# Moving the norms, transposes and QKV projections of all batches into the attention-only first stretch of a fused attention and two-expert block

## The chip, the cores and the metric

One core of a Trainium2 chip. The metric is the time of one execution on the device in microseconds: 2125.48 us is the median of three runs of the kernel before (2123.47 to 2126.18). Lower is better.

## The reference

Four batches of 1024 rows and 1024 columns, fp32. Eight heads of 16 columns; two of three experts for each batch, chosen by the router's scores of the batch's first row.

```python
def attention(x):                       # per batch, xn = layernorm(x)
    qk = (xn @ Wqk.T + bqk)             # 1024 -> 2 x 128, q and k of 8 heads
    v  = (xn @ Wv.T + bv)               # 1024 -> 128
    p  = softmax(q @ k.T) / sqrt(128)   # 8 heads of 1024 x 1024
    return (p @ v) @ Wo.T + bo          # 128 -> 1024
x = x + layernorm(attention(x))
h = layernorm(x)
gate = softmax([h, ratio_of_mean_abs(h)] @ gate_w + gate_b)   # 3 scores a row
j0, j1 = top two experts of row 0; t0, t1 = top two scores of each row, normalised
y = t0 * expert[j0](h) + t1 * expert[j1](h)
    # expert e: f_e(h @ w1[e] + b1[e]) @ w2[e] + b2[e]; f = tanh, gelu, silu
x = x + layernorm(y)
```

## The kernel before, in words

**Numbers.** Matmuls of fp32 data are three fp16 products (`THREE`: high by high, low by high, high by low); a tile is therefore split into a high half, made by ScalarE, and a low half, made by VectorE (`low`, L1129). GpSimd scales and splits the expert weights w1 and w2 in 48 pieces (`split`, L640: three operations a piece), which SyncE loads, and stores to DRAM for later.

**Slots.** The order of all work is written out by slots K. The first stretch has `FIRST` = 149 slots and holds the attention of batch 0 alone (plan `BARE`, L99). After it each batch has 192 slots of expert work: two jobs (experts) of 96 slots, 48 for the first layer and 48 for the second, each slot a third of a group's products, about eight matmuls of 512 columns (`expert_third`, L856). Beside the experts of batch b stands the attention of batch b+1 by the plan `BESIDE` (L103); the experts of the last batch stand alone. Each engine runs through the slots in one fixed order, and within a slot through a fixed list; it waits on semaphores, so a wait in one slot holds up all later ones on that engine.

**Attention of a batch.** For each of 8 row tiles: a load of x by SyncE (`load_x`), statistics on VectorE (`tile_stats`), three operations on one column on GpSimd (`finish_stats`), normalisation, eight transposes on TensorE into a pair of PSUM banks (`front_tile`, L692), high half (`front_high`, L951) and low half (`front_low`, L1147). Then the projections (`qk_unit` L704, `v_unit` L722), whose queries and keys go through DRAM into the row layout of `qa` and `kz` (`store_qk`, `place_qk`). Then 64 units of maxima: two score matmuls into a bank pair (`maxima`, L735), which VectorE reduces (L1174). Transposed, these are subtracted inside the score matmuls: 64 units of scores (`scores`, L760, into one bank pair), exponentials on ScalarE (L984), and after each two the value product (`values`, L778). Last the tail: head outputs, output projection, norm, residual on GpSimd, second norm, transposes, router (`heads_tile` to `sums`).

In the first stretch of this kernel the maxima use two bank pairs in turn (`max_bank`, L345), the second half of the scores two (`score_bank`, L348), and the tail's transposes two (`turn_bank`, L351), since the experts' banks 0 and 1 are free there. In the shared stretches each has one pair. Statistics of the next batch's tiles begin in slots 0 to 26 of a shared stretch, its maxima in slot 38, its scores in slot 78, its heads in slot 114. 31 of the 48 weight pieces are split in the first stretch (`SPLIT_SLOT`, L112), one every 3.4 slots at first; 17 in the first shared stretch.

ScalarE applies the expert's function in `hidden` (L1020, lines 1029 and 1030), under a branch on the expert's number.

## Time and profile before

| | us |
|---|---|
| Median of three runs | 2125.48 (2123.47 to 2126.18) |
| The profiled execution, whole time | 2122.1 |
| Its span, first to last instruction | 2120.1 |
| Busy in the span: TensorE, VectorE, ScalarE, GpSimd | 1956.9, 946.7, 762.8, 485.9 |
| First expert matmul starts at | 295.3 |
| Last one ends at | 2110.2 |

The profile is one execution. Times of instructions are from the hardware's records; PE is TensorE, DVE VectorE, ACT ScalarE, POOL GpSimd, SP SyncE. "L718" is a line of the kernel. PEclk is the part of TensorE's full clock (2.4 GHz) that was granted in a stretch. A releaser is what ended an engine's idle time.

### The profile page before, as it was taken

How to read it: one execution, taken by the hardware profiler on the slowest of the kernel's cores; microseconds unless marked ns; L12 is line 12 of the kernel's file. 1: busy time of each engine (PE TensorE's matmuls, PEld its weight loads, DVE VectorE, ACT ScalarE, POOL GpSimd, SP SyncE). 2: the span in 40 equal slices, each digit the busy share in tenths (PEclk: the TensorE clock that was granted, in tenths of full speed). 3: DMA queues.
4: the chain of work that ended last, by engine and by line, in shares of the span. 5: the costliest groups of instructions: out<-in, count | busy, mean ns of one | idle time of the engine just before them, and what ended most of it. 6: DMA issues, size and time to landing. Idle time of an engine off the chain costs nothing.

```text
span 2120.1 us, 26756 instructions
## 1 busy us (share of the span) xinstructions
PE 1956.9 (92%) x10928; PEld 843.1 (40%) x10928; DVE 946.7 (45%) x1417; ACT 762.8 (36%) x900; POOL 485.9 (23%) x580
## 2 busy tenths in 40 slices
PE   5756659999998999999999999999999999999998
PEld 3311334433232454543333455543333454444443
DVE  6863554476412355347523355447623363122122
ACT  4046632212577543220355543220345552220211
POOL 5495647500001242000001252000001252000013
PEclk8779869999999999999999999999999999999999
DMA  5683466521212346221231346320231254212323
GB/s 174 239 294 112 167 215 236 173 121 61 91 61 81 108 158 230 94 85 41 79 122 60 110 149 230 124 85 31 80 130 40 102 178 146 113 60 80 124 84 131
DMA packets 93142, 264.86 MB, mean 125 GB/s; under 512 B 11088, under 2 KB 47184, under 8 KB 84304
## 3 DMA queue, kind: packets, MB, share of 16 engines
q1 hardware_dynamic: 93008, 263.06, 34.7%
q8 instruction: 86, 1.41, 0.3%
q14 instruction: 48, 0.39, 0.1%
HBM read 181.10 MB, written 81.92 MB: 124 GB/s over the span
## 4 chain that ended last, share of the span: by engine, by line
PE 79%; DVE 6%; ACT 6%; POOL 4%; issue 3%; DMA 1%; SPq 1%; POOLq 0%; ACTq 0%; DVEq 0%
PE ps L888 29%; PE ps L899 29%; PE ps L789 5%; PE ps L718 4%; PE ps L774 3%; PE ps L748 3%; ACT p L984 2%; PE ps L731 2%; PE ps L823 1%; POOL xres L632 1%; PE ps L701 1%; PE ps L838 1%; POOL wso L649 1%; ACT L984 1%; ACT L1029 1%
## 5 line engine op out<-in xcount | busy, mean ns | idle before, releaser
L888 PE MATMUL ps<-ht,wring 128*128 128x512 f16 x3072 | 709.0, 383 | 10.4 <-DMA wring<-scr_w 10.4
L899 PE MATMUL ps<-wring,hid 128*128 128x512 f16 x3072 | 700.8, 380 | 0.0
L888 PEld LDWEIGHTS ps<-ht,wring 128*128 128x128 f16 x3072 | 291.3, 99 | 404.4 <-issue 91.7
L899 PEld LDWEIGHTS ps<-wring,hid 128*128 128x128 f16 x3072 | 288.0, 98 | 367.8 <-issue 54.5
L1174 DVE TENSOR_REDUCE mpart<-ps 128x2 f32<-128x1024 f32 x256 | 309.8, 1225 | 183.9 <-PE ps L748 183.2
L984 ACT ACTIVATE p<-ps 128x1024 f32<-128x1024 f32 x256 | 261.0, 1023 | 310.5 <-PE ps L774 310.2
L1301 DVE TENSOR_TENSOR hid<-act,hid 128x512 f16<-128x512 f32 x128 | 98.0, 766 | 448.3 <-ACT hid L1030 448.3
L1029 ACT ACTIVATE act<-ps,b 128x512 f32<-128x512 f32 x128 | 87.7, 685 | 306.6 <-PE ps L888 306.3
L619 POOL TENSOR_TENSOR vare_y<-mv_y,eps 128x1 f32<-128x1 f32 x32 | 6.1, 190 | 806.2 <-DVE mv_y L1126 806.2
L1320 DVE SCALAR_TENSOR_TENSOR zt<-ps,tvs,zt 128x512 f32<-128x512 f32 x128 | 95.4, 745 | 181.0 <-PE ps L899 181.0
L789 PE MATMUL ps<-p,v 128*32 128x512 f32 x1024 | 141.4, 625 | 12.2 <-ACT p L984 12.2
L774 PE MATMUL ps<-qa,kz 50*128 50x512 f16 x512 | 99.9, 392 | 43.5 <-ACT p L984 31.9
L748 PE MATMUL ps<-kz,qa 48*128 48x512 f16 x512 | 107.4, 418 | 19.1 <-DVE mpart L1174 19.1
L619 POOL TENSOR_TENSOR vare_o<-mv_o,eps 128x1 f32<-128x1 f32 x32 | 6.1, 190 | 405.0 <-DVE mv_o L1329 405.0
L945 ACT ACTIVATE zt<-zt,shift_o,rstd_o 128x1024 f32<-128x1024 f32 x32 | 39.6, 1238 | 157.6 <-POOL shift_o L626 157.6
L718 PE MATMUL ps<-xt,wqkv 128*128 128x512 f16 x384 | 88.0, 387 | 6.7 <-issue 6.7
L1030 ACT ACTIVATE hid<-ps,b 128x512 f16<-128x512 f32 x128 | 87.4, 683 | 0.0
L638 POOL TENSOR_TENSOR zt<-zt,x1b 128x1024 f32<-128x1024 f32 x32 | 75.9, 2373 | 44.4 <-ACT zt L945 29.6
L748 PEld LDWEIGHTS ps<-kz,qa 48*128 48x128 f16 x512 | 24.8, 94 | 130.1 <-DVE mpart L1174 70.9
L632 POOL TENSOR_TENSOR xres<-y_a,xres 128x1024 f32<-128x1024 f32 x24 | 56.5, 2353 | 81.8 <-ACT y_a L945 81.8
L774 PEld LDWEIGHTS ps<-qa,kz 50*128 50x128 f16 x512 | 24.5, 94 | 124.6 <-ACT p L984 61.7
L619 POOL TENSOR_TENSOR vare_x<-mv_x,eps 128x1 f32<-128x1 f32 x64 | 16.1, 252 | 218.1 <-DVE mv_x L1126 218.0
(132 smaller groups left out, 1584.0 us busy)
## 6 DMA issues: line engine op xcount, KB each, us to landing
wring<-scr_w SPq DMA_DIRECT2D x64, 1024.0 KB, 5.9
scr_w<-wso SPq DMA_DIRECT2D x36, 512.0 KB, 4.9
xa<-in_x SPq DMA_DIRECT2D x32, 512.0 KB, 5.6
xres<-in_x SPq DMA_DIRECT2D x32, 512.0 KB, 4.4
scr_x<-xres SPq DMA_DIRECT2D x32, 512.0 KB, 2.6
scr_z<-zt SPq DMA_DIRECT2D x32, 512.0 KB, 2.6
zt<-scr_z SPq DMA_DIRECT2D x32, 512.0 KB, 4.2
x1b<-scr_x SPq DMA_DIRECT2D x32, 512.0 KB, 3.8
```

The source lines that it names most:

```text
L718: last = pe.matmul(ps[:, QKV[m], :], wqkv[:, w, c, m * HD:(m + 1) * HD], x_half(b, half)[a][:, c, :], start=i == 0, stop=i == len(products ...
L748: last = pe.matmul(ps[:, max_bank(b, i) + j, :], qa[rows, hp, qt * P:(qt + 1) * P], kz[rows, hp, kh * BANK:(kh + 1) * BANK], start=True, s ...
L774: last = pe.matmul(ps[:, score_bank(b, i) + j, :], kz[rows, hp, kt * P:(kt + 1) * P], qa[rows, hp, qh * BANK:(qh + 1) * BANK], start=True, ...
L789: last = pe.matmul(ps[32 * j:32 * (j + 1), O_BANK, :], v32[:, row:row + 32], p32[:, i % 2, j, :], start=kt == 0, stop=kt == TT - 1)
L888: last = pe.matmul(dst, wring[:, slot, c, w, f % 2 * P:(f % 2 + 1) * P], ht[a][:, c, half * BANK:(half + 1) * BANK], start=third == 0 and ...
L899: last = pe.matmul(dst, hid[a][:, c, t * P:(t + 1) * P], wring[:, 2 * dh:2 * dh + 2, c, w, :], start=c == 0 and i == 0, stop=c == DC - 1 a ...
L984: nc.scalar.activation(p32[:, step % 2, 2 * pair:2 * pair + 2, :], ps[:, bank:bank + 2, :], ACT.Exp).then_inc(exp_done, 1)
L1029: nc.scalar.activation(act32[:, n % 2, :], ps[:, EXPERT[g % 2], :], func, bias=bias, scale=1.0 / WS)
L1030: nc.scalar.activation(hid[0][:, f, cols], ps[:, EXPERT[g % 2], :], func, bias=bias, scale=1.0 / WS).then_inc(act_done, 1)
L1174: nc.vector.reduce_max(mpart[:, kh, col:col + 5:4], ps[:, bank:bank + 2, :], AX.X).then_inc(max_free, 1)
L1301: nc.vector.tensor_tensor(hid[1][:, f, cols], act32[:, n % 2, :], hid[0][:, f, cols], ALU.subtract).then_inc(hid_done, 1)
L1320: ins = nc.vector.scalar_tensor_tensor(out=z, in0=ps[:, EXPERT[g % 2], :], scalar=tvs[:, col:col + 1], in1=z, op0=ALU.mult, op1=ALU.add)
```

## The change

Statistics, normalisation, transposes and QKV projections of batches 1 to 3 are done in the first stretch, one tile every four slots from slot 10 (`A_STATS`) and the projections of a half batch in thirds of a unit over slots 27 to 37 of every sixteen (`A_PIECE`). Their transposes go to bank pair 0, their projections to bank 7. Split queries and keys are stored in a DRAM buffer with a place for each batch, values in another; `place_qk` and `load_v` bring in those of batch b+1 after the last value product of batch b. The maxima and scores of batch 0 now use one bank pair each. The tiles in flight lie where the experts' `ht` and `hid` lie later. All eight residual tiles have a buffer of their own. 40 of the 48 weight pieces are split in the first stretch, one every 2.5 slots, and 8 in the first shared one. The plan `BESIDE` has no fronts any more: maxima from slot 2, scores from 42, heads from 78, second norms from 146. The projection weights are no longer stored to DRAM and loaded again. The first stretch has 148 slots.

```diff
+FIRST = 148
 SLOTS = 192
...
-
-
-BARE = plan(front=range(8), lags=(2, 2, 3, 4), qk={8: 0, 9: 1, 12: 2, 13: 3},
-            v={15: (0, 1), 17: (2, 3), 19: (4, 5), 21: (6, 7)}, maxima=16, join=(48, 80), scores=55,
-            heads=(91, 97, 103, 109, 122, 124, 126, 128), hlags=(1, 3, 5, 7),
-            hidden=(120, 122, 124, 126, 131, 133, 135, 137), glags=(1, 3, 5), sums=143, onward=148)
-BESIDE = plan(front=(0, 3, 6, 9, 17, 20, 23, 26), lags=(1, 3, 3, 4), qk={14: 0, 15: 1, 31: 2, 32: 3},
-              v={16: (0, 1), 17: (2, 3), 33: (4, 5), 34: (6, 7)}, maxima=38, join=(70, 102), scores=78,
-              heads=(114, 121, 128, 135, 150, 154, 158, 162), hlags=(2, 3, 5, 6),
-              hidden=(146, 150, 154, 158, 162, 166, 170, 174), glags=(2, 3, 5), sums=180, onward=185)
...
+
+BARE = plan(maxima=15, join=(47, 79), scores=54,
+            heads=(90, 97, 104, 111, 121, 123, 125, 127), hlags=(1, 3, 5, 7),
+            hidden=(119, 121, 123, 125, 130, 132, 134, 136), glags=(1, 3, 5), sums=142, onward=147)
+BESIDE = plan(maxima=2, join=(34, 66), scores=42,
+              heads=(78, 85, 92, 99, 110, 117, 124, 131), hlags=(2, 3, 5, 6),
+              hidden=tuple(146 + 3 * t for t in range(TT)), glags=(2, 3, 5), sums=173, onward=178)
+
+
+
+X_STATS = {t: t for t in range(TT)}
+QK_MM = {8: 0, 9: 1, 12: 2, 13: 3}
+V_MM = {15: (0, 1), 17: (2, 3), 19: (4, 5), 21: (6, 7)}
+AHEAD = (NB - 1) * TT
+A_STATS = {10 + 4 * f: f for f in range(AHEAD)}
+A_LOAD = moved(A_STATS, -6)
+A_NORM, A_TURN, A_HIGH, A_LOW = (moved(A_STATS, by) for by in (2, 3, 4, 5))
+A_PIECE = {27 + 16 * h + 4 * m + i: (3 * h + m, i) for h in range(AHEAD // 4) for m in range(3) for i in range(3)}
+A_EVAC = {27 + 16 * h + 4 * m + 3: 3 * h + m for h in range(AHEAD // 4) for m in range(3)}
 
 
 PLACE = ((4, 0, 1, 4), (0, 1, 2, 3))
 
 NSPLIT = 48
-SPLIT_SLOT = {(9 + 17 * n // 5 if n < 24 else 91 + 7 * (n - 24) if n < 31 else FIRST + 2 + 11 * (n - 31) // 5): n
-              for n in range(NSPLIT)}
+SPLIT_SLOT = {(10 + 5 * n // 2 if n < 40 else FIRST + 2 + 3 * (n - 40)): n for n in range(NSPLIT)}
 RING = 4
 
...
     def oo_bank(t):
         return PAIR[0] if t < 4 else O_BANK
 
-    def y_buf(t):
-        return y_a if t < 4 or t % 2 == 0 else y_b
-
-    def max_bank(b, i):
-        return PAIR[0] if b or i % 2 else EXPERT[0]
-
-    def score_bank(b, i):
-        return EXPERT[0] if b == 0 and i >= PAIRS // 2 and i % 2 else S_BANK
-
-    def turn_bank(b, t):
-        return EXPERT[0] if b == 0 and t % 2 else TAIL_TP
-
-    def x_tile(b, t):
-        return xa[:, t % 3, :] if b else xa0[:, t, :]
-
-    def x_half(b, half):
-        return xt0 if b == 0 and half else xt
+    def y_buf(b, t):
+        return y_b0 if b == 0 and t > 4 and t % 2 else y_a
+
+    def mt_bank(b, qh):
+        return (MT_BANK if qh == 0 else EXPERT[0]) if b == 0 else (O_BANK, OT_BANK)[qh]
+
+    def x_half(half):
+        return xt0 if half else xt
+
+    def front_bank(b, t):
+        return EXPERT[0] if b else PAIR[t % 2]
+
+    def state_tiles(b):
+        return xn if b else xn0
+
+    def of_ahead(j):
+
+        return j // 3, j % 3
...
         def load_x(b, t):
-            if t >= 3:
-                sp.wait_ge(front_tp, b * TT + t - 2)
-            else:
-                sp.wait_ge(tail_norm, b * TT)
-                sp.wait_ge(x1_stored[t], b * 32)
-            sp.dma_start(xa[:, t % 3, :], x_v[b, t]).then_inc(xa_landed[t % 3], 16)
-
...
+        def store_ahead(j):
+            h, m = of_ahead(j)
+            if m < 2:
+                sp.wait_ge(a_split, 2 * h + m + 1)
+                cols = slice(h % 2 * BANK, (h % 2 + 1) * BANK)
+                for i in range(2):
+                    sp.dma_start(scr["qk"][h // 2 + 1, m, i, :, cols], qkas[:, 2 * m + i, :]
+                                 ).then_inc(a_stored[m], 16)
+            elif h % 2:
+                sp.wait_ge(va_done, h + 1)
+                sp.dma_start(scr["v"][h // 2 + 1], va[:]).then_inc(va_stored, 16)
+
         def place_qk(b, half):
-            sp.wait_ge(qk_stored[half], (b + 1) * 64)
             if b:
+                for m in range(2):
+                    sp.wait_ge(a_stored[m], (2 * b + half - 1) * 32)
                 sp.wait_ge(pv_done, b * 32)
             else:
+                sp.wait_ge(qk_stored[half], 64)
                 sp.wait_ge(dve_consts, 1)
             cols = slice(half * BANK, (half + 1) * BANK)
-            src = scr["qk"].rearrange("m i (hp j e) t -> m i j e hp t", hp=HP, j=2)
+            src = scr["qk"][b].rearrange("m i (hp j e) t -> m i j e hp t", hp=HP, j=2)
             for j in range(2):
                 for slot in range(3):
                     r = j * HR + slot * E
                     sp.dma_start(qa[r:r + E, :, cols], src[0, slot % 2, j][:, :, cols]).then_inc(qk_placed[half], 16)
                     sp.dma_start(kz[r:r + E, :, cols], src[1, slot // 2, j][:, :, cols]).then_inc(qk_placed[half], 16)
+
+        def load_v(b):
+            sp.wait_ge(va_stored, b * 16)
+            sp.wait_ge(pv_done, b * 32)
+            sp.dma_start(v32[:], scr["v"][b]).then_inc(v_landed, 16)
 
...
+                if b == 0 and k - 1 in A_EVAC:
+                    store_ahead(A_EVAC[k - 1])
                 if k - 2 in s.join:
                     store_maxima(b, s.join[k - 2])
                 if k - 3 in s.join:
...
-                    load_residual(b, s.hturn[k] + 4)
+                if b + 1 < NB and k - 6 in s.copy and s.copy[k - 6] == 3:
+                    place_qk(b + 1, 0)
+                    load_v(b + 1)
+                if b + 1 < NB and k - 9 in s.copy and s.copy[k - 9] == 3:
+                    place_qk(b + 1, 1)
...
+                pe.wait_ge(front_lo, n)
+                if n == TT + 17:
+                    pe.wait_ge(mlo_done, 2)
+            elif t >= 2:
+                pe.wait_ge(front_lo, t - 1)
+            bank = front_bank(b, t)
             dst = ps[:, bank:bank + 2, :].rearrange("p a (c q) -> p (a c) q", q=P)
             for c in range(DC):
...
+                last = pe.transpose(dst[:, c, :], xa[:, t, c * P:(c + 1) * P], ident[:])
             last.then_inc(front_tp, 1)
...
+        def ahead_piece(j, i):
+            h, m = of_ahead(j)
+            src = xta[h % 2]
+            if i == 0:
+                if m:
+                    pe.wait_ge(a_qk32, 2 * h + m)
+                elif h:
+                    pe.wait_ge(va_done, h)
+                    if h >= 3:
+                        pe.wait_ge(o_norm, h - 2)
+                else:
+                    pe.wait_ge(v_done, TT)
+                if m == 0:
+                    pe.wait_ge(front_lo, TT + 4 * h + 4)
+            products = [(a, w, c) for a, w in THREE for c in range(DC)]
+            if m < 2:
+                a, w = THREE[i]
+                for c in range(DC):
+                    last = pe.matmul(ps[:, OT_BANK, :], wqkv[:, w, c, m * HD:(m + 1) * HD], src[a][:, c, :],
+                                     start=i == 0 and c == 0, stop=i == 2 and c == DC - 1)
+            else:
+                for u in ((0,), (1, 2), (3,))[i]:
+                    for n, (a, w, c) in enumerate(products):
+                        last = pe.matmul(ps[:, OT_BANK, u * HD:(u + 1) * HD], src[a][:, c, u * P:(u + 1) * P],
+                                         wqkv[:, w, c, 2 * HD:3 * HD], start=n == 0, stop=n == len(products) - 1)
+            if i == 2:
+                last.then_inc(a_mm, 1)
...
                 pe.wait_ge(qk_placed[kh], (b + 1) * PLACES * 16)
-            if i == 0:
-                pe.wait_ge(front_lo, (b + 1) * TT)
-            if b and i:
+            if i:
                 pe.wait_ge(max_free, b * MAXIMA + i)
-            elif i >= 2:
-                pe.wait_ge(max_free, i - 1)
+            elif b:
+                pe.wait_ge(y_done, b * TT)
+            else:
+                pe.wait_ge(front_lo, TT)
...
         def turn_maxima(b, qh):
             pe.wait_ge(max_joined, b * 2 + qh + 1)
-            if qh == 0:
-                pe.wait_ge(v_done, (b + 1) * TT)
+            if b == 0 and qh == 0:
+                pe.wait_ge(v_done, TT)
+            elif b == 0:
+                pe.wait_ge(front_lo, TT + 17)
+            elif qh == 0:
+                pe.wait_ge(gate_done, b)
             else:
                 pe.wait_ge(o_norm, b * 4 + 1)
-            pe.transpose(ps[:, MT_BANK[qh], 0:P], mrow[:], ident[:]).then_inc(mt_done, 1)
+            pe.transpose(ps[:, mt_bank(b, qh), 0:P], mrow[:], ident[:]).then_inc(mt_done, 1)
...
                 pe.wait_ge(m_placed[qh], (b + 1) * 64)
-            if b or i <= PAIRS // 2:
-                if i:
-                    pe.wait_ge(exp_done, b * PAIRS + i)
-            else:
-                pe.wait_ge(exp_done, i - 1)
-            if b == 0 and i == PAIRS // 2:
-                pe.wait_ge(max_free, MAXIMA)
+            if i:
+                pe.wait_ge(exp_done, b * PAIRS + i)
+            elif b:
+                pe.wait_ge(tail_lo, b * TT)
             for j in range(2):
                 rows = slice(j * HR, j * HR + SROWS)
-                last = pe.matmul(ps[:, score_bank(b, i) + j, :], kz[rows, hp, kt * P:(kt + 1) * P],
+                last = pe.matmul(ps[:, S_BANK + j, :], kz[rows, hp, kt * P:(kt + 1) * P],
                                  qa[rows, hp, qh * BANK:(qh + 1) * BANK], start=True, stop=True)
...
+            if b == 0:
+                pe.wait_ge(va_done, min(unit + 3, AHEAD // 4))
             for q in range(4):
...
                 back(b, s.copy[k - 1])
+            if b == 0:
+                for u in V_MM.get(k, ()):
+                    v_unit(u)
+                if k in A_TURN:
+                    front_tile(A_TURN[k] // TT + 1, A_TURN[k] % TT)
+                if k in A_PIECE:
+                    ahead_piece(*A_PIECE[k])
...
+        def ahead_evac(j):
+            h, m = of_ahead(j)
+            act.wait_ge(a_mm, j + 1)
+            if h or m:
+                act.wait_ge(a_split, 2 * h + m)
+            nc.scalar.activation(qka32[:], ps[:, OT_BANK, :], ACT.Identity, bias=bqk[:, m:m + 1], scale=1.0 / WS
+                                 ).then_inc(a_qk32, 1)
 
...
                 if k in s.scores:
                     probs(b, s.scores[k])
+                if b == 0 and k in A_NORM:
+                    front_normal(A_NORM[k] // TT + 1, A_NORM[k] % TT)
+                if b == 0 and k in A_HIGH:
+                    front_high(A_HIGH[k] // TT + 1, A_HIGH[k] % TT)
+                if b == 0 and A_EVAC.get(k, 2) % 3 < 2:
+                    ahead_evac(A_EVAC[k])
...
+        def split_qk(src, halves, m):
+            link(nc.vector.tensor_copy(halves[:, 2 * m, :], src[:]))
+            return nc.vector.tensor_tensor(halves[:, 2 * m + 1, :], src[:], halves[:, 2 * m, :], ALU.subtract)
+
...
+        def ahead_split(j):
+            h, m = of_ahead(j)
+            if m < 2:
+                dve.wait_ge(a_qk32, 2 * h + m + 1)
+                if h:
+                    dve.wait_ge(a_stored[m], 32 * h)
+                split_qk(qka32, qkas, m).then_inc(a_split, 1)
+                return
+            dve.wait_ge(a_mm, j + 1)
+            dve.wait_ge(va_ready, 1)
+            if h % 2 == 0 and h:
+                dve.wait_ge(va_stored, h // 2 * 16)
+            for u in range(4):
+                last = v_rows(va, h % 2 * 4 + u, ps[:, OT_BANK, u * HD:(u + 1) * HD])
+            last.then_inc(va_done, 1)
 
...
                 if k - 2 in s.copy:
                     head_outputs(b, s.copy[k - 2])
+                if b == 0:
+                    for u in V_MM.get(k, ()):
+                        v_unit(u)
+                    if k in A_LOW:
+                        front_low(A_LOW[k] // TT + 1, A_LOW[k] % TT)
+                    if k in A_STATS:
+                        front_stats(A_STATS[k] // TT + 1, A_STATS[k] % TT)
+                    if k in A_EVAC:
+                        ahead_split(A_EVAC[k])
                 if k in s.heads:
...
```

## Rows read from the trace of the kernel before

**Rows 1.** windows: PE, PEld, DVE, ACT, POOL busy us (count), PEclk, DMA share, GB/s
```profile
0.00:295.30 295.30, 175.75 (x1197) 75.50 (x1198) 170.27 (x263) 126.60 (x141) 180.04 (x189) 0.77 0.55 190
295.30:815.10 519.80, 491.73 (x2732) 207.55 (x2733) 240.84 (x347) 217.51 (x245) 138.58 (x148) 0.97 0.37 133
815.10:1297.60 482.50, 479.66 (x2733) 205.10 (x2732) 232.74 (x354) 177.14 (x215) 68.46 (x105) 1.00 0.31 110
...
1778.50:2110.20 331.70, 331.66 (x1537) 150.17 (x1535) 68.61 (x97) 63.23 (x83) 26.93 (x33) 1.00 0.28 105
```

**Rows 2.** timeline of TensorE inside batch 2's expert stretch (start, duration, both us)
```profile
1304.51 1.04 PE L701 MATMUL ps<-ident,xa 128*128 128x128 f32 x8
1305.38 5.34 PE L888 MATMUL ps<-ht,wring 128*128 128x512 f16 x24
...
1340.81 2.84 PE L731 MATMUL ps<-wqkv,xt 128*128 128x128 f16 x48
...
1376.45 5.34 PE L718 MATMUL ps<-xt,wqkv 128*128 128x512 f16 x24 [0.72 <-issue]
```

**Rows 3.** windows, the first 48 slots of batch 0's and of batch 1's expert stretch
```profile
295.30:433.80 138.50, 131.11 (x757) 65.82 (x758) 66.09 (x76) 29.75 (x43) 80.35 (x64) 0.97 0.68 237
815.10:941.60 126.50, 125.78 (x758) 65.01 (x757) 55.93 (x83) 32.23 (x45) 9.76 (x21) 1.00 0.38 134
```

**Rows 4.** windows, slots 96 to 143 of batch 0's and of batch 1's expert stretch
```profile
550.40:710.90 160.50, 141.95 (x723) 47.54 (x722) 39.11 (x72) 114.81 (x122) 17.76 (x28) 0.96 0.23 83
1058.30:1193.50 135.20, 135.20 (x724) 46.47 (x722) 41.10 (x72) 71.98 (x90) 18.22 (x28) 1.00 0.27 98
```

**Rows 5.** groups of instructions of ScalarE, 550 to 711 us
```profile
L1029 ACT ACT_TABLE_LOAD x16 | 20.5, 1283 | 0.3
```

**Rows 6.** groups of ScalarE, 1297.6 to 1425 us (hidden layer, batch 2's first expert)
```profile
L1029 ACT ACT_TABLE_LOAD x1 | 1.3, 1283 | 0.0
```

**Rows 7.** windows of the first stretch's stages after the fronts
```profile
63.00:122.00 59.00, 30.96 (x233) 12.36 (x230) 48.21 (x49) 0.28 (x1) 37.67 (x28) 0.61 0.74 255
122.00:165.00 43.00, 30.89 (x198) 6.57 (x198) 29.17 (x29) 25.77 (x26) 41.34 (x30) 0.86 0.83 293
165.00:229.00 64.00, 44.00 (x269) 10.71 (x265) 18.60 (x41) 43.72 (x50) 34.80 (x40) 0.92 0.35 124
229.00:295.30 66.30, 30.47 (x309) 21.70 (x302) 37.74 (x94) 32.92 (x44) 36.29 (x46) 0.63 0.47 163
```

**Rows 8.** timeline of the first stretch, maxima alone and maxima beside scores
```profile
95.03 9.14 DVE L1174 TENSOR_REDUCE mpart<-ps 128x2 f32<-128x1024 f32 x8
...
137.21 2.13 POOL L649 TENSOR_TENSOR wso<-wst,wso 128x1024 f16<-128x1024 f32 x1
...
139.31 0.39 PE L748 MATMUL ps<-kz,qa 48*128 48x512 f16 x2
...
139.54 0.38 PE L774 MATMUL ps<-qa,kz 50*128 50x512 f16 x2
...
139.74 2.36 DVE L1174 TENSOR_REDUCE mpart<-ps 128x2 f32<-128x1024 f32 x2 [0.69 <-PE ps L748]
...
139.96 1.02 ACT L984 ACTIVATE p<-ps 128x1024 f32<-128x1024 f32 x1 [0.51 <-PE ps L774]
...
141.57 2.14 POOL L649 TENSOR_TENSOR wso<-wst,wso 128x1024 f16<-128x1024 f32 x1
```

**Rows 9.** groups of instructions by form, 0 to 295 us
```profile
L1174 DVE TENSOR_REDUCE mpart<-ps 128x2 f32<-128x1024 f32 x64 | 74.3, 1221 | 21.9 <-PE ps L748 21.7
...
L1132 DVE TENSOR_TENSOR xt<-ps,xt 128x1024 f16<-128x1024 f32 x8 | 9.6, 1200 | 2.2 <-ACT xt L960 2.2
...
L1124 DVE BATCH_NORM_STATS2 stats_x<-xa 128x6 f32<-128x512 f32 x9 | 6.1, 677 | 1.8 <-DMA xa<-in_x 1.7
...
L1157 DVE TENSOR_TENSOR qks<-qk,qks 128x512 f16<-128x512 f32 x4 | 4.2, 1049 | 0.1
```

**Rows 10.** chain of waits, 180 to 297 us (start, duration, engine)
```profile
274.63 2.13 POOL wso L649
```

370 lines of the change are left out of this document (177 added, 193 removed).

## The prediction

> **What bounds the kernel now.** I read the windows of each stage first [rows 1]. The first 295.3 us belong to the attention of batch 0 alone: TensorE has work for 175.75 us of them and is granted 0.77 of its clock. Then come 519.8, 482.5 and 480.9 us (815.1 to 1297.6 and 1297.6 to 1778.5), in each of which a batch's experts and the next batch's attention share TensorE, and 331.7 us with the last batch's experts alone. In the shared stretches TensorE is busy 479.66 of 482.5 us at clock 1.00, so every matmul taken out shortens them by its own time. In the first stretch TensorE idles, and in-order handoffs set the pace. The change moves work from the full place to the loose one. The question is how much of it the loose place absorbs.
>
> **What leaves the shared stretches.** In the TensorE timeline, eight transposes of one tile hold up the experts for 0.87 us (1304.51 to 1305.38; the row's 1.04 includes 0.17 of overlap with the next group). In the same way 24 projection matmuls of 512 columns cost 5.18 and 48 of 128 columns 2.68 [rows 2]. A batch has 8 tiles, 4 and 4 such groups: 7.0 + 20.7 + 10.7 = 38.4 us. Nothing else hides it there; with the 0.72 us pause ahead of the group at 1376.45, 39.1 us. Three batches: 117 us. The VectorE, ScalarE and GpSimd work and the SyncE loads of these tiles leave too, and cost nothing there either way, being covered by TensorE.
>
> Batch 0's stretch has two excesses of its own. Its first 48 slots took 138.5 us against 126.5 for the same slots one batch later, at clock 0.97 against 1.00 and with GpSimd busy 80 against 10 us [rows 3]: weight splits stand ahead of the tiles' statistics on GpSimd. About 4.6 of the 12 us is extra busy time at the start, which stays; 7.4 are idle, and go with the tiles and with nine of the 17 splits. Second, slots 96 to 143 took 160.5 against 135.2 [rows 4]: ScalarE reloads its table for nearly every expert group (16 loads of 1283 ns at L1029, and then the exponentials' table again) because the exponentials run beside an expert function of another table [rows 5]. 25.3 us over 16 groups is 1.6 us each. The scores move from slots 78 to 141 to slots 42 to 105, so only three such groups are left in this batch: 20.5 us gained. But in batches 1 and 2 it is the first expert that has the foreign table [rows 6], and its last three groups (slots 42 to 48) now meet exponentials: 4.5 us lost in each.
>
> Sum of the stretches: 117 + 7.4 + 20.5 - 9 = 136 us gained. The loads of queries, keys and values (25 DMAs on SyncE behind the last value product) have over 20 slots before the next maxima need them, and the store and three loads of the projection weights go: nothing for both.
>
> **What the first stretch gets.** Before, its stages took 63, 59, 43, 64 and 66.3 us: fronts, maxima, maxima beside scores, scores, tail [rows 7]. 24 tiles and their projections (TensorE 115 us at full clock) come in, in an order by slots, one tile in four slots, and nine slots of sixteen carry a third of a projection (1.73 us, from 5.18). The second pair of banks of the maxima and scores is given up. So a slot's maxima can't start until VectorE has reduced those of the slot before. From the matmuls' start to the reduce is 0.43 us, and to the exponential 0.42 (139.31 to 139.74, 139.54 to 139.96) [rows 8]; the reduce is 1.22, statistics twice 0.68 and a short one, 1.45 together, the low half 1.20, a projection's split 1.05 and a cast, 1.5 together [rows 9].
>
> I followed four slots at a time. In the slot with statistics and split VectorE needs 1.65 (handoff and reduce), 1.45 and 1.5, and only then comes the next reduce, 1.2: the third maxima start 5.85 us after the first. TensorE meanwhile has 2.0 us of work. Then low half and reduce to 8.3, then maxima, transposes and a third: 11.2 us. With the wait of a half's first third on the low half in its own slot it is 12.2, without projections 9.8. Sixteen slots: 12.2 + 11.2 + 11.2 + 9.8 = 44.4 us, 2.8 a slot, where the two bank pairs gave 1.14 (eight reduces in 9.14 us [rows 8]).
> - Up to slot 26: 63 + 30 (values projections in turn with maxima, 2.7 a slot): 93 us.
> - Slots 26 to 53, maxima and projections: 28 slots at 2.8: 78.
> - Slots 54 to 77, scores and a value product (1.0) too: a group of four is 12.6 (13.7, 12.7, 9.8): 24 slots at 3.05 and a copy: 74.
> - Slots 78 to 117, without maxima: four slots are 10.9 us, of which TensorE works 9.3 (four score pairs 0.25, two value products, 0.87, three thirds), 7.4 without projections, 9 to 10.4 for the last three groups, without tiles: ten groups, 98. The stage before had the same four output tiles and two copies in its 64 us; at 1.3 a slot its scores are 52, so these are 12: 110.
> - Tail: 66.3 less 1 (its chain from the last copy) less 4: splits stand in it on GpSimd, last of them at 274.63 [rows 10], and the new order has no split there: 61.
>
> That is 416 us. **GpSimd** is not the bound: nine more splits at 4.36 (137.21 to 141.57 [rows 8]) add 39 us to its 180 [rows 1], and the tiles' one-column operations come on top, in a longer stretch. Behind SyncE's new waits (the stores of the split projections) stand x loads and weight loads, issued six and five slots ahead: covered, and if that cover is gone GpSimd starves, about 5 us. DMA moves 190 GB/s in 295 us [rows 1]; some 26 MB more in 131 us more is 193.
>
> **The clock** is the unknown cost. It stood at 0.61 where maxima alone came every 1.14 us, at 0.86 and 0.92 with scores and values between them, 1.00 in the shared stretches [rows 1, 7]. Bounds: nothing at 1.00; at 0.61 and lower, four slots of maxima go from 11.2 to 15.5 us and of both from 12.6 to 20, together 56 us. The nearest rows are 0.86 and 0.92, so I take 10. First stretch: 426, up by 131.
>
> The Trainium skill ("TensorE: Matmul & The Clock Gate", section "HAM oscillation") says that bursts of matmuls with waits between them fall back to the half clock and start cold every time. By that rule each group without projections hands the next one a slow start, an estimated 20 us in place of 10, and the sum ends 5 us above the kernel before. The trace has both: a clock of 0.61 and of 0.92 over matmuls that come with waits between them [rows 7].
>
> **Sum:** 2120.1 + 131 - 136 = 2115, 5 us less; the 2 us around the span stay. The profiled execution took 2122.1 beside a median of 2125.5, so the median becomes 2120.
>
> **Rivals.**
> 1. The engines run ahead of each other better than my groups of four, and each stage goes by its busiest engine. VectorE has 34.8 us of work in 16 slots (16 reduces, 4 tiles of 2.65, the splits and value rows), 2.2 a slot instead of 2.8 and 3.05; TensorE 31 in the score stage, against 40. That is 17 + 20 + 23 = 60 us less; half of it is plausible: 2120 - 30 = 2090. For: TensorE never pauses in the shared stretches, where the maxima have one bank pair already. Against: there 1.73 us of experts stand in every slot; here work comes in lumps.
> 2. Slower: the half clock. TensorE stays at 1.2 GHz through slots 26 to 53 and half of 54 to 77: 26 + 15 us in place of 10, 2120 + 31 = 2151. It decides from 9 us more than I took. For: 0.61 [rows 7], and every 16 slots a group has only maxima and transposes. Against: matmuls at half clock fill the pauses themselves, and with scores and values between the maxima the clock did come back, to 0.86 [rows 7].
> 3. The stretches don't shrink by what leaves: maxima in slots 2 to 41 now stand beside hidden layers, whose low halves share VectorE, and scores beside the second layer. A fifth of a microsecond in 64 slots of three batches is 38 us at most; half: 2139. For: VectorE is in order, and the experts' bank waits behind it. Against: ten slots of maxima stood beside a hidden layer within 815.1 to 941.6, where TensorE was busy 125.78 of 126.5 us [rows 3].
>
> **Chances.** My own case 0.40, rival 1 0.27, rival 2 0.23, rival 3 0.10. A measurement can tell 0.2% here, 4 us. My own case lies on that bound and is off by 10 either way: 0.20 faster, 0.14 same, 0.06 slower. Rival 1 is faster. Rivals 2 and 3 are slower but for 0.02. Faster 0.47, same 0.16, slower 0.37. The range takes in rivals 1 (2090), 3 (2139) and 2 (2151), with a few us of my own error: 2085 to 2160. My own case alone: 2108 to 2133.
>
> **What would show it.** The windows: first expert matmul at about 426 us instead of 295.3, stretches of about 453, 447, 446 and 331.7. The timeline: maxima 2.8 us apart in slots 26 to 53, with VectorE the releaser; clock 0.85 to 0.95 there. Table loads at L1029: about three per stretch instead of 16 in the first. The chain of the last 20 us of the first stretch without a split. A first stretch under 400 us means rival 1. One over 440 with a clock under 0.8 in the middle means rival 2. If a shared stretch is over 455, with DVE as the releaser of maxima, rival 3 holds. I am wrong altogether if GpSimd or a DMA is the commonest releaser in the first stretch.

## The result and the profile after

| | before | after |
|---|---|---|
| Median, us | 2124.47 (2122.82 to 2126.18, 4 runs) | 2108.43 (2106.97 to 2112.5, 4 runs) |
| Ratio after to before | | 0.9928 [0.991, 0.9945] |
| Profiled execution, its span | 2122.1, 2120.1 | 2112.5, 2110.8 |
| First expert matmul | 295.3 | 443.06 |
| The four stretches | 519.8, 482.5, 480.9, 331.7 | 443.97, 441.07, 441.08, 331.68 |

The change is faster by 0.72% [0.55, 0.9], 16 us by the medians. The profiled execution of after is the slowest of its four, and that of before, at 2122.1 us, is under the fastest of its four, so the spans differ by 9.3 us only. The account below is of these two executions: the first stretch costs 147.8 us more, the three shared stretches 157.1 less.

Windows of the kernel after by stretch, columns as in [rows 1]:

```profile
0.00:443.06 443.06, 307.25 (x2252) 159.46 (x2253) 247.90 (x403) 185.97 (x201) 251.03 (x292) 0.85 0.57 186
443.06:887.03 443.97, 440.86 (x2380) 177.81 (x2381) 200.31 (x295) 173.32 (x207) 88.23 (x102) 1.00 0.35 122
887.03:1328.10 441.07, 439.48 (x2381) 177.52 (x2380) 202.35 (x298) 171.90 (x206) 65.20 (x88) 1.00 0.31 106
...
1769.18:2100.86 331.68, 331.68 (x1537) 150.19 (x1535) 68.61 (x96) 63.26 (x83) 26.92 (x32) 1.00 0.28 102
```

Beside [rows 1]: TensorE's busy time went from 175.75 to 307.25 us in the first stretch, 131.5 more, and the stretch grew by 147.8. The moved work is 115 us at full clock by the forecast, and the stretch grew by more than that. How much of the growth is the moved work's own time, and how much the waits and the banks that came with it, the experiments tell. In a shared stretch TensorE went from 479.66 to 439.48 busy. The last batch is untouched.

Windows of the stages of the first stretch after: from the first maxima to slot 26, slots 26 to 53 (maxima), 54 to 77 (with scores), 78 to 116 (scores alone), and the tail:

```profile
62.65:95.10 32.45, 20.68 (x241) 16.63 (x240) 23.52 (x33) 6.79 (x6) 20.03 (x22) 0.89 0.77 252
95.10:178.90 83.80, 57.15 (x404) 29.94 (x403) 55.95 (x70) 18.77 (x19) 57.77 (x58) 0.84 0.56 189
178.90:257.30 78.40, 61.92 (x406) 23.59 (x404) 48.10 (x65) 37.83 (x39) 50.52 (x50) 0.87 0.71 242
257.30:369.90 112.60, 95.77 (x718) 43.28 (x717) 49.60 (x91) 63.69 (x71) 72.13 (x81) 0.95 0.51 169
369.90:443.06 73.16, 32.78 (x327) 22.96 (x325) 35.49 (x94) 33.63 (x44) 28.94 (x38) 0.60 0.44 121
```

No engine is full in the two middle stages: in slots 26 to 53 TensorE is busy 57.15 of 83.80 us, VectorE 55.95, GpSimd 57.77. TensorE and VectorE wait for each other. The waits of the kernel after, 95 to 372 us (what waited, for what: us in total, times, longest):

```profile
ACT p L1059 <- PE ps L828: 74.9, 39, 6.5
POOL vare_x L643 <- DVE mv_x L1211: 62.4, 17, 11.0
DVE mpart L1269 <- PE ps L801: 58.2, 30, 4.3
...
ACT xa L1007 <- POOL shift_x L649: 29.2, 7, 5.3
PE ps L801 <- DVE mpart L1269: 26.8, 20, 2.9
```

TensorE waits most for VectorE's reduce, VectorE for TensorE's maxima. GpSimd waits for VectorE, and of the others only ScalarE waits for GpSimd (29.2 us, for the shift of a tile's normalisation).

One group in detail. Timeline of the kernel after, slots 42 to 46, where a half batch's projections begin:

```profile
141.34 0.61 PE L801 MATMUL ps<-kz,qa 48*128 48x512 f16 x2
...
143.27 0.61 PE L801 MATMUL ps<-kz,qa 48*128 48x512 f16 x2 [1.32 <-DVE mpart L1269]
...
145.65 1.22 DVE L1217 TENSOR_TENSOR xta<-ps,xta 128x1024 f16<-128x1024 f32 x1
...
147.01 3.57 PE L778 MATMUL ps<-xta,wqkv 128*128 128x512 f16 x8 [3.14 <-DVE xta L1217]
...
150.52 0.61 PE L801 MATMUL ps<-kz,qa 48*128 48x512 f16 x2
151.06 2.80 PE L778 MATMUL ps<-xta,wqkv 128*128 128x512 f16 x8
...
155.04 1.89 PE L778 MATMUL ps<-xta,wqkv 128*128 128x512 f16 x8
...
156.87 0.39 PE L801 MATMUL ps<-kz,qa 48*128 48x512 f16 x2
```

TensorE waits 3.14 us for the low half of the tile whose transposes are in the slot before, and is then granted 1.2 GHz: eight matmuls take 3.57 us where the full clock needs 1.89, the two maxima 0.61 where it needs 0.39. The four slots take 15.53 us (141.34 to 156.87). The two groups after it took 10.9 and 11.1, all of it at full clock.

### The profile page after: what moved, and what is told of

Same layout as the page of the kernel before. It is cut to its first block, busy times and chain, and to the rows that moved or that the text cites. A ratio compares the mean times of both kernels' runs of the same rounds, so it can differ in the third digit from the quotient of the medians.

```text
span 2110.8 us, 26739 instructions
## 1 busy us (share of the span) xinstructions
PE 1958.7 (93%) x10928; PEld 842.5 (40%) x10928; DVE 923.2 (44%) x1393; ACT 768.9 (36%) x905; POOL 499.9 (24%) x606
## 4 chain that ended last, share of the span: by engine, by line
PE 87%; DVE 6%; ACT 3%; issue 2%; POOL 1%; DMA 0%; POOLq 0%; SPq 0%; ACTq 0%; DVEq 0%
PE ps L956 32%; PE ps L945 32%; PE ps L846 5%; PE ps L801 4%; PE ps L828 3%; PE ps L778 3%; DVE mpart L1269 2%; PE ps L882 2%; PE ps L895 2%; PE ps L733 1%; PE ps L783 1%; PE ps L745 1%; PE ps L904 1%; DVE xta L1217 1%; DVE stats_x L1210 1%
## 5 line engine op out<-in xcount | busy, mean ns | idle before, releaser
L945 PE MATMUL ps<-ht,wring 128*128 128x512 f16 x3072 | 698.9, 380 | 10.7 <-DMA wring<-scr_w 10.7
L956 PE MATMUL ps<-wring,hid 128*128 128x512 f16 x3072 | 693.8, 379 | 0.1
L801 PE MATMUL ps<-kz,qa 48*128 48x512 f16 x512 | 102.8, 398 | 39.7 <-DVE mpart L1269 39.3
L828 PE MATMUL ps<-qa,kz 50*128 50x512 f16 x512 | 100.9, 391 | 11.3 <-ACT p L1059 10.4
L778 PE MATMUL ps<-xta,wqkv 128*128 128x512 f16 x288 | 76.6, 414 | 19.9 <-DVE xta L1217 16.6
L655 POOL TENSOR_TENSOR xres<-y_a,xres 128x1024 f32<-128x1024 f32 x30 | 70.6, 2353 | 98.6 <-ACT y_a L1007 98.6
L1217 DVE TENSOR_TENSOR ht<-ps,ht 128x1024 f16<-128x1024 f32 x32 | 39.1, 1221 | 106.2 <-ACT ht L1095 106.2
L733 PE MATMUL ps<-ident,xa 128*128 128x128 f32 x256 | 43.9, 328 | 20.8 <-ACT xa L1007 12.7
```

Source lines behind the costliest of these rows:

```text
L778: last = pe.matmul(ps[:, OT_BANK, :], wqkv[:, w, c, m * HD:(m + 1) * HD], src[a][:, c, :], start=i == 0 and c == 0, stop=i == 2 and c == D ...
L801: last = pe.matmul(ps[:, PAIR[0] + j, :], qa[rows, hp, qt * P:(qt + 1) * P], kz[rows, hp, kh * BANK:(kh + 1) * BANK], start=True, stop=True)
L828: last = pe.matmul(ps[:, S_BANK + j, :], kz[rows, hp, kt * P:(kt + 1) * P], qa[rows, hp, qh * BANK:(qh + 1) * BANK], start=True, stop=True)
L945: last = pe.matmul(dst, wring[:, slot, c, w, f % 2 * P:(f % 2 + 1) * P], ht[a][:, c, half * BANK:(half + 1) * BANK], start=third == 0 and ...
L956: last = pe.matmul(dst, hid[a][:, c, t * P:(t + 1) * P], wring[:, 2 * dh:2 * dh + 2, c, w, :], start=c == 0 and i == 0, stop=c == DC - 1 a ...
```

## The experiments

What was open after the result: whether the middle of the first stretch is paced by **handoffs** (a wait from engine to engine in each slot, and lumps of VectorE work between), by the **work** of TensorE, by the **half clock**, or by **GpSimd**; what the given-up bank pairs cost; and what the table loads cost. Medians:

| kernel | us | ratio to before | first expert matmul |
|---|---|---|---|
| after | 2108.43 | 0.9928 [0.991, 0.9945] | 443.1 |
| shift | 2091.74 | 0.9823 [0.9772, 0.9874] | 422.8 |
| turn2 | 2105.29 | 0.988 [0.9829, 0.9932] | 435.6 |
| warm | 2108.25 | 0.9898 [0.9847, 0.9949] | 439.0 |
| thin | 2078.94 | 0.9761 [0.9696, 0.9827] | 409.1 |
| shift_turn | 2086.74 | 0.9801 [0.977, 0.9833] | 417.4 |
| onebank | 2157.09 | 1.0127 [1.0094, 1.016] | 333.3 |
| few31 | 2116.48 | 0.9942 [0.9923, 0.9961] | 443.3 |
| late8 | 2142.14 | 1.0066 [1.0046, 1.0086] | 440.9 |
| onetable | 2107.69 | 0.9917 [0.99, 0.9933] | 440.8 |
| onetable_b | 2104.38 | 0.9906 [0.9876, 0.9936] | 300.2 |
| pair2 | 2074.53 | 0.9761 [0.9745, 0.9777] | 405.4 |

The first four after "after" ran beside runs of before that spread more (2121.64 to 2142.55), hence their wide intervals and a ratio that flatters them: turn2's gain of 3 us over after can't be told from none by the medians alone. The start of the first expert matmul varies too: late8 and onetable have the first stretch of after unchanged, and there it came at 440.9 and 440.8 instead of 443.1, since the first maxima already started at 60.9 instead of 62.65 us. So the lengths of stages say more than that start.

**shift: the tiles two slots earlier.** A half's first third of a projection then no longer waits for a low half made in its own slot.

```diff
-A_STATS = {10 + 4 * f: f for f in range(AHEAD)}
+A_STATS = {max(10, 8 + 4 * f): f for f in range(AHEAD)}
...
-        return (MT_BANK if qh == 0 else EXPERT[0]) if b == 0 else (O_BANK, OT_BANK)[qh]
+        return (MT_BANK if qh == 0 else PAIR[0]) if b == 0 else (O_BANK, OT_BANK)[qh]
...
```

The second line moves the transposed second maxima to another bank. Two waits that the old bank needed go with it.

> The statistics, norm, transposes and low half of each early tile are moved two slots forward, so that they no longer share a slot with a projection's split, and a half's first third no longer waits for the low half of its own slot; the second transposed maxima go to bank 2. Handoff theory (VectorE's lumps and that wait set the pace): groups of four slots with projections in slots 26 to 53 fall from 10.6 to 15.5 us to about 9, all groups without a wait at the start of a half; first expert matmul from 443.1 to 410 to 420; ratio to before 0.978 to 0.983. Clock theory (TensorE's half clock after the groups without projections makes the first groups slow): those groups stay at 13 or more, first expert matmul 435 to 443. Work theory (TensorE's own added matmuls fill the stretch): within 3 us of 443.

Measured 2091.74 us, 17 us under after; the first expert matmul comes 20.3 us earlier. The same four slots in shift's timeline (its lines stand two lower):

```profile
140.55 1.22 DVE L1215 TENSOR_TENSOR xta<-ps,xta 128x1024 f16<-128x1024 f32 x1
140.69 0.61 PE L799 MATMUL ps<-kz,qa 48*128 48x512 f16 x2 [1.92 <-DVE mpart L1267]
142.96 0.61 PE L799 MATMUL ps<-kz,qa 48*128 48x512 f16 x2 [1.66 <-DVE mpart L1267]
145.26 3.62 PE L776 MATMUL ps<-xta,wqkv 128*128 128x512 f16 x8
...
153.24 0.39 PE L799 MATMUL ps<-kz,qa 48*128 48x512 f16 x2
```

The low half is ready before the group begins, the third of a projection starts without a wait, and four slots take 12.55 us instead of 15.53. Slots 26 to 53, 54 to 77 and 78 to 116 took 77.0, 69.1 and 105.6 us instead of 83.8, 78.4 and 112.6; slot 26 came 4.0 us later (99.1).

The wait is not the whole of it. The first groups of slots 26 and 42 gained 3.5 and 3.0 us, those of slots 58 and 74 gained 5.4 and 3.9 (16.71 to 11.34, 16.69 to 12.75), with the clock at 1.00 and 0.87 there instead of 0.77 and 0.80. And the other groups of slots 26 to 53 did not fall to the expected 9 us: 10.7, 11.1, 8.6, 11.7 and 11.1 against 10.6, 11.1, 9.7, 10.9 and 11.1. The trace has a cost that the expectation left out. In after the second operation of a projection's split took 0.69 us each time in slots 26 to 53; in shift it falls beside GpSimd's splitting of weights, and took 2.50 us all four times, its end 0.5 to 0.6 us after that of GpSimd's instruction. First after, then shift:

```profile
113.28 0.69 DVE L1229 TENSOR_TENSOR qkas<-qka,qkas 128x512 f16<-128x512 f32 x1
```

```profile
112.80 2.18 POOL L671 TENSOR_TENSOR wso<-wst,wso 128x1024 f16<-128x1024 f32 x1
...
113.03 2.50 DVE L1227 TENSOR_TENSOR qkas<-qka,qkas 128x512 f16<-128x512 f32 x1
```

VectorE's busy time in slots 26 to 53 rose from 55.95 to 63.85 us, 7.2 of it by these four. That they hold the groups above 9 us is likely but not shown: no run keeps the two apart.

**turn2: two bank pairs for the transposes of batch 0's tail again.** The diff had taken away `turn_bank` along with the other two.

```diff
+    def turn_bank(b, t):
+        return EXPERT[0] if b == 0 and t % 2 else TAIL_TP
...
-            bank = TAIL_TP
+            bank = turn_bank(b, t)
...
```

> Gives the tail of the first stretch its second bank pair for the transposes back, nothing else. Bank theory: the tail (slot 117 to the first expert matmul, 73.1 us) gets 5 to 6 us shorter, first expert matmul at 437 to 438, median about 2103. Rival (the tail is set by the chain of residual, statistics and output tiles, and the transposes wait only beside it): 0 to 1 us. The shared stretches stay at 444, 441, 441 and 331.7 us either way.

The first expert matmul came 7.5 us earlier (435.6), 6.3 of it in the tail: 435.6 - 368.7 = 66.9 us, against 443.1 - 369.9 = 73.2; the rest stands ahead of it. TensorE's timeline at the end of the tail shows what changed. After (a tile's transposes wait for the low half of the one before):

```profile
422.37 1.94 PE L895 MATMUL ps<-ident,xn 128*128 128x128 f32 x8 [2.46 <-DVE ht L1217]
...
426.78 1.94 PE L895 MATMUL ps<-ident,xn 128*128 128x128 f32 x8 [1.85 <-DVE ht L1217]
```

and turn2 (they wait for the normalisation, 3.2 us apart instead of 4.4):

```profile
414.21 1.97 PE L902 MATMUL ps<-ident,xn 128*128 128x128 f32 x8 [1.25 <-ACT xn L1014]
...
417.43 1.97 PE L902 MATMUL ps<-ident,xn 128*128 128x128 f32 x8 [0.63 <-ACT xn L1014]
```

Batch 0's stretch took 446.2 us instead of 444.0, so 5 of the 7.5 are left at its end. Of these 2.2 us, 1.65 stand behind a pause of TensorE of 2.2 us in the second expert, which after has too (it ends at 714.15 us here, at 721.02 in after). Here the value product behind it took 1.31 us and the next eight expert matmuls 3.30, at a clock of 0.62; in after they took 1.06 and 1.90, at 1.00.

**warm: matmuls without use where TensorE waits.** Ten of 384 columns ahead of the low-half wait, and twelve in slots 41 and 42 of every sixteen. They keep the clock up; the twelve wait for their bank, and no other wait is changed.

```diff
...
                 if m == 0:
+                    for _ in range(10):
+                        pe.matmul(ps[:, OT_BANK, 0:3 * HD], wqkv[:, 0, 0, 0:HD], wqkv[:, 0, 0, :], start=True, stop=True)
                     pe.wait_ge(front_lo, TT + 4 * h + 4)
...
+                if 41 <= k <= 106 and (k - 41) % 16 < 2:
+                    keep_warm((k - 41) // 16, 6)
```

> Adds matmuls whose result nobody reads (384 columns, 6 in each of two slots at the end of a group without projections and 10 ahead of a half's first third, where TensorE waits for the low half anyway). Clock theory: the granted clock in slots 26 to 77 goes from about half for 48 of 162 us to half for under 15, and the first group of each half from 14.8 to 16.7 us to 12 to 14: first stretch 10 to 15 us shorter. Handoff theory: the clock rises, but the groups lose at most 1 us each, and the added matmuls cost as much: within 3 us of 443.1, or slower.

Measured 2108.25 us, no gain. Windows of slots 26 to 53 and 54 to 77:

```profile
95.30:177.70 82.40, 61.59 (x436) 34.22 (x437) 55.93 (x70) 18.76 (x19) 57.76 (x58) 0.90 0.56 186
177.70:252.10 74.40, 64.50 (x449) 26.64 (x448) 48.33 (x65) 38.00 (x39) 50.55 (x50) 0.93 0.75 260
```

The clock rose from 0.84 and 0.87 to 0.90 and 0.93. The group of slots 42 to 45 took 12.4 us at full clock instead of 15.5, those of 58 and 74 took 14.0 instead of 16.7, also at full clock; that of 26 stayed at 0.75 and took 13.2 instead of 14.8. So the half clock costs about 3 us in each first group. The stages gained only 1.4 and 4.0 us, since other groups grew. Those that begin without projections and now end with six of the added matmuls took 0.5 to 2 us more (slot 38: 9.7 to 11.4; 54: 10.7 to 11.2; 70: 9.3 to 10.4; 86: 9.1 to 11.0). That of slot 34 has none of them and went from 11.1 to 12.7, because the clock fell at another place than in after: 124.4 to 129.0 us ran at 0.66 (113 to 124, with TensorE busy 7.5 us of 11, at 1.00), and 48 matmuls of 128 columns took 4.33 us instead of 2.85. The half clock has a price here, and added work took as much.

**thin: the moved projections do one of their eight steps** (their outputs are therefore not the projections; an eighth of TensorE's work for them is left; by [rows 2] that takes 7/8 of 94 us of it away at full clock, 82 us).

```diff
-                for c in range(DC):
-                    last = pe.matmul(ps[:, OT_BANK, :], wqkv[:, w, c, m * HD:(m + 1) * HD], src[a][:, c, :],
-                                     start=i == 0 and c == 0, stop=i == 2 and c == DC - 1)
+                last = pe.matmul(ps[:, OT_BANK, :], wqkv[:, w, 0, m * HD:(m + 1) * HD], src[a][:, 0, :],
+                                 start=i == 0, stop=i == 2)
...
```

> The early projections do only one of the eight steps of 128 input columns (their values, and so the output for batches 1 to 3, leave out seven eighths of that sum); every wait and handoff stays. TensorE loses 82 us of work at full clock. Work theory: the first stretch falls by 60 to 80 us. Handoff theory: slots 26 to 53 fall from 83.8 us by 10 or less, slots 54 to 77 from 78.4 by 12 or less, slots 78 to 117 from 112.6 by about 25 to 30, where TensorE worked 9.3 of 10.9 us in each group: 40 to 50 us in all.

Measured 2078.94 us (two runs), 29.5 us under after; the first expert matmul came 34 us earlier, less than either theory gave. Windows of slots 26 to 53, 54 to 77 and 78 to 116:

```profile
96.00:170.50 74.50, 39.08 (x150) 17.76 (x149) 55.93 (x70) 18.32 (x19) 56.83 (x57) 0.50 0.63 208
170.50:234.70 64.20, 45.86 (x258) 13.44 (x257) 48.19 (x65) 37.82 (x39) 49.10 (x49) 0.81 0.86 298
234.70:333.40 98.70, 68.30 (x382) 23.61 (x381) 49.91 (x89) 62.73 (x70) 73.24 (x79) 0.83 0.56 192
```

In slots 26 to 53 the clock is 0.50 throughout, and still the stage takes 74.5 us, only 9.3 less than with all the work: four slots take 10.5 to 11.0 us in all six groups that have projections, against 10.6 to 11.1 in the ordinary ones of after. So the handoffs and VectorE's lumps set the time of four slots there, whether TensorE projects or not, and the projections' work fits into the waits, except in the first group of a half. Further on it fits less: slots 54 to 77 took 14.2 us less (12 or less was expected). Slots 78 to 116 took 13.9 less, where 25 to 30 were expected; TensorE is busy 68.30 of 98.70 us there, and what takes its place as the pace was not followed.

**shift_turn: both edits.**

> Both edits at once: the tiles two slots earlier and the tail's transposes on two bank pairs. Handoff theory: the two act at different places (slots 26 to 117, and the tail), so they add: first expert matmul at 422.8 - 7.4 = 415.4 us, batch 0's stretch 444 to 446, time 2091.7 - 5 = 2087 us (2085 to 2089). Clock theory (the gain of each comes from a warmer TensorE, and the tail is cold either way): the second edit adds nothing, 2092.

Measured 2086.74 us. The two add. A clock theory had no gain for the second edit.

**onebank: the kernel before with one bank pair each for the maxima and scores of the first stretch.** Nothing is moved.

```diff
-        return PAIR[0] if b or i % 2 else EXPERT[0]
+        return PAIR[0]
...
-        return EXPERT[0] if b == 0 and i >= PAIRS // 2 and i % 2 else S_BANK
+        return S_BANK
...
```

> The kernel before with one bank pair for the maxima and one for the scores of the first stretch, nothing moved. It prices the bank pairs given up. Handoff theory: a maxima slot goes from 1.14 to 1.65 us (0.43 handoff and 1.22 reduce), with a half clock about 1.9; 32 slots of maxima alone +16 to +24, 32 with scores and values +0.3 to +0.5 each, +10 to +16: the first expert matmul at 320 to 335 us instead of 295, the time 2150 to 2165. Work theory (VectorE's 1.22 us are the bound and the handoff lies beside them): under 8 us more, below 2134.

Measured 2157.09 us, 30 more than the runs of before beside it (2127.12), and the first expert matmul at 333.3, 38.0 later. Windows of onebank's maxima alone, and of maxima beside scores and scores alone, for [rows 7]:

```profile
63.00:142.00 79.00, 31.57 (x238) 12.95 (x237) 50.39 (x49) 0.28 (x1) 45.98 (x33) 0.61 0.60 199
142.00:204.00 62.00, 42.21 (x249) 7.43 (x245) 31.92 (x32) 33.69 (x35) 40.07 (x30) 0.83 0.63 233
204.00:264.00 60.00, 41.57 (x218) 10.12 (x218) 18.49 (x40) 37.35 (x41) 30.65 (x35) 0.84 0.26 91
```

79 us for 59, with 238 matmuls for 233. The next two windows divide the work at another slot than [rows 7] does, so only their sum compares: 122 us for 107, with 467 matmuls in both. That the second bank pairs were worth about 38 us in the kernel before is shown. Of the 147.8 us by which the first stretch grew in the change, a like amount may be theirs too; that is not shown, for beside the moved work their worth can differ. pair2 below gives the maxima their second pair back for slots 15 to 52 and gains 12 us.

**few31: 31 pieces split in the first stretch, as before, 17 in the first shared one.**

```diff
-SPLIT_SLOT = {(10 + 5 * n // 2 if n < 40 else FIRST + 2 + 3 * (n - 40)): n for n in range(NSPLIT)}
+SPLIT_SLOT = {(10 + 7 * n // 2 if n < 31 else FIRST + 2 + 11 * (n - 31) // 5): n for n in range(NSPLIT)}
```

> The changed kernel with 31 instead of 40 weight pieces split in the first stretch, as the kernel before had, and 17 in the first shared one. Handoff theory: GpSimd is not the bound, the first expert matmul stays within 3 us of 443; batch 0's stretch 444 to 448, so the time 2106 to 2113 us. Rival (GpSimd and its shared port with VectorE slow the first stretch): nine splits of 4.3 us fewer, first expert matmul at 425 to 433, time 2095 to 2102.

The first expert matmul stayed at 443.3: GpSimd is not the bound, though it was busy 251 of 443 us. Batch 0's stretch took 450.3 us instead of 444.0, which is outside the 444 to 448 expected; hence 2116.48 us. Of these 6.3 us, 4.6 stand in its first 48 slots, 112.3 against 107.7, and belong to the nine pieces. Another 1.7 stand in the second expert, behind the same pause as in turn2 (eight matmuls at half clock, 3.50 us), and say nothing of the pieces. In the first 48 slots TensorE waited 4.1 us for VectorE's reduces, and VectorE's low halves of the hidden layer took 1.34 us each for 0.74, first after, then few31:

```profile
L1397 DVE TENSOR_TENSOR hid<-act,hid 128x512 f16<-128x512 f32 x16 | 11.8, 739 | 2.9 <-ACT hid L1109 2.9
```

```profile
L1397 DVE TENSOR_TENSOR hid<-act,hid 128x512 f16<-128x512 f32 x15 | 20.0, 1335 | 1.7 <-ACT hid L1109 1.7
```

**late8: the plan of the shared stretches eight slots later**, to move the exponentials away from the foreign tables of batches 1 and 2.

```diff
-BESIDE = plan(maxima=2, join=(34, 66), scores=42,
-              heads=(78, 85, 92, 99, 110, 117, 124, 131), hlags=(2, 3, 5, 6),
+BESIDE = plan(maxima=10, join=(42, 74), scores=50,
+              heads=(86, 93, 100, 107, 118, 123, 128, 133), hlags=(2, 3, 5, 6),
```

> The changed kernel with the plan of the shared stretches 8 slots later: no exponentials stand beside the first expert's hidden layer, whose table differs from theirs in batches 1 and 2, and two more beside that of batch 0's second expert. By the 1.6 us per group with a table load of the kernel before: batches 1 and 2 4.5 us less each (436.5), batch 0 about 3 more: 2102. By the prices that the changed kernel showed (2.0 us for three groups): 439.0, 439.0 and 445.5, the time 2106. If the loads are hidden altogether: no change, 2108.

Measured 2142.14 us, 34 more than after, by something that none of the expectations had. Batch 0's stretch took 467.3, the next two 445.3 and 446.2. TensorE's and SyncE's waits in late8, 507 to 556 us:

```profile
PE ps L956 <- DMA wring<-scr_w: 10.5, 1, 10.5
...
SPq L432 <- DVE ms L1281: 54.8, 1, 54.8
```

SyncE stood 54.8 us at the store of the maxima (L432), with the second layer's weight loads behind it. It issued the first of them at 538.79, and TensorE, which wants them at slot 48, began with them at 552.61, 10.5 us late. In the kernel after the same wait is 37.2 us and the loads are issued at 531.04, for slot 48 at 550.7. So the place of the join is tied to the layer boundary by SyncE's queue. The rest of the 34 us is not of this kind: slots 96 to 111 of batch 0, where exponentials now meet the foreign table in five groups and ScalarE pauses as told in the last section, took 58.0 us instead of 43.2. TensorE was busy 48.90 us of them instead of 40.13, since the later plan also puts more scores into these slots. Late8 says nothing clean of a single table load.

**onetable and onetable_b: tanh as the function of all three experts**, in the kernel after and in the kernel before. No table load is left after the start.

```diff
-                for e, func in enumerate((ACT.Tanh, ACT.Gelu, ACT.Silu)):
+                for e, func in enumerate((ACT.Tanh, ACT.Tanh, ACT.Tanh)):
```

> The changed kernel with tanh as the function of all three experts (the computation differs there: gelu and silu are left out), so that experts and exponentials share one table. It prices the table loads of the new order. By the prices read from the changed kernel's own stages: batch 0's stretch 3.2 us shorter (440.8), batches 1 and 2 2.0 each (439.1), in all 7 us: 2101. By the 1.6 us a group of the forecast: 4.8, 4.5 and 4.5, in all 14: 2094. If TensorE's queue covers them: no change, 2108.

> The kernel before with tanh as the function of all three experts (gelu and silu are left out). It tests that the 25.3 us by which slots 96 to 143 of batch 0 were longer than those of batch 1 are table loads. If they are: batch 0's stretch 519.8 - 25 = 495, the others as they were, 2126 - 25 = 2101. Rival (batch 0's scores are slower for another reason, such as the weight splits on GpSimd): the stretch stays over 510.

onetable: batches 1 and 2 took 439.10 us each instead of 441.07, the 2.0 expected. Batch 0's took 445.6 instead of 440.8 expected, because of a pause of another kind, told in the last section; so the total was 2107.69 and not 2101. onetable_b: batch 0's stretch 496.7 instead of 519.8, and 2104.38 us (its runs spread from 2098.28 to 2115.74, and its unchanged first stretch took 4.9 us more in the profiled one). Slots 96 to 143 took 139.2 us instead of 160.5: 21.3 of the 25.3 us of excess [rows 4] were table loads, 1.3 us for each of 16 groups. The other 4.0 stand in slots 96 to 111, which took 48.2 us here against 44.3 one batch later; the pause stands there in the kernel before too.

**pair2: shift_turn, and the maxima of slots 15 to 52 on two bank pairs.** The pair that the scores use is idle until slot 54.

```diff
+    def max_bank(b, i):
+        return S_BANK if b == 0 and i < 38 and i % 2 else PAIR[0]
...
-            if i:
+            if b == 0 and 2 <= i <= 38:
+                pe.wait_ge(max_free, i - 1)
+            elif b == 0 and i == 1:
+                pass
+            elif i:
                 pe.wait_ge(max_free, b * MAXIMA + i)
...
             elif b:
                 pe.wait_ge(tail_lo, b * TT)
+            else:
+                pe.wait_ge(max_free, 38)
...
```

> The tiles two slots earlier, the tail's transposes on two bank pairs (2086.7 us together), and the maxima of slots 15 to 52 on two bank pairs again, the second being the one that the scores use from slot 54. Handoff theory: with the second pair a reduce no longer waits for its own matmuls, and a group of four slots goes by VectorE's 9 us of work instead of 11: seven groups 14 us less and some 3 before slot 26, the first expert matmul at 400 us, 2070 (2068 to 2077). Rival (the lumps of work between the maxima set the pace whatever the banks, or a half clock takes it back): under 5 us less, 2082 or more.

Measured 2074.53 us, 12.2 under shift_turn and 34 under after: the fastest kernel of the study, 2.4% under before. Two of its windows, the whole first stretch and slots 26 to 53:

```profile
0.00:405.37 405.37, 297.65 (x2253) 159.20 (x2253) 265.72 (x403) 185.07 (x201) 250.40 (x292) 0.87 0.60 203
88.20:163.90 75.70, 54.91 (x401) 30.29 (x401) 65.37 (x75) 18.30 (x19) 59.88 (x62) 0.87 0.67 234
```

The gain lies mostly where it was expected least: the eleven slots from 15 to 25 took 26.6 us instead of 37.7 (32.4 in the kernel after), slots 26 to 53 took 75.7 instead of 77.9. There a group is 9.5 to 10.9 us at its ordinary places, but the first of a half took 14.9 and 13.6 us against 12.6 and 11.3 of shift_turn. The clock was 0.68 and 0.66 in them against 0.66 and 0.74, and VectorE was busy 9.7 us of each against 7.3. Slots 54 to 77 took 3.2 us more. That was not followed further. A projection's split takes 2.5 us beside GpSimd here too.

## Why the prediction was right, and where it was not

The direction and the range held; the forecast of 2120 was 11.6 us too high, and 2108.43 lies at the edge of my own case alone (2108 to 2133). The mechanism was the one of my own case: the shared stretches gain what leaves them, the first stretch is paced by handoffs and pays most of it back. Two sizes were off, in opposite directions, by 17 and 21 us, and nearly cancelled in the profiled executions: forecast -5, measured -9.3. That the sum came so near is in part luck.

**The first stretch, forecast 426, measured 443.1.** Slot 26 at 95.1 us (93). Slots 26 to 53 took 83.8 (78), 54 to 77 took 78.4 (74), 78 to 117 took 112.6 (110), and the tail 73.2 (61); the forecast had 10 us for the clock on top.
- The four-slot groups were right. Ordinary ones took 10.6, 11.1, 10.9 and 11.1 us where I had 11.2, and 12.2 and 12.8 where I had 12.6 and 12.7. thin shows the reason to be the one given: with next to no projections, and at half clock, they take the same time in slots 26 to 53. One term in them was off: cast and split were put at 1.5 us by [rows 9] and took 1.07 there (0.38 and 0.69); the 2.50 us in shift show what the term depends on. Rival 1, in which each stage goes by its busiest engine, fell.
- The first group of a half was forecast at 12.2 and 13.7 us, and took 14.8, 15.5, 16.7 and 16.7. At the full clock warm gave 12.4 and 14.0. They were 11.9 us over in four groups (2.6 + 3.3 + 3.0 + 3.0), of which warm took 10.1 back (1.6 + 3.1 + 2.7 + 2.7), the first at clock 0.75: nearly all of it is the half clock. My term was 10. Here the Trainium skill ("TensorE: Matmul & The Clock Gate", section "HAM oscillation") says that bursts with waits between them start cold, and by that rule the sum had 20. The trace agrees on the place, behind every group without projections (3.57 us for eight matmuls at 147.01), and the size lies by the 10. Rival 2 named its signs, over 440 and a clock under 0.8 in the middle: the first came and the second didn't (0.84 and 0.87).
- **The step that failed is the tail**: "66.3 less 1 less 4 = 61". Measured 73.2, 12 us more. I had seen the change give up two of the double banks and priced them, and passed over the third, `turn_bank`, which the diff removes in the same lines. turn2 puts it at 6.3 us. The 4 us for the splits were not there either: with the bank pair back and no split in the chain the tail takes 66.9 us, as before, so taking them out of the chain [rows 10] gained nothing that shows.
- The price of the other two pairs was in the forecast only within the 2.8 us a slot for 1.14. onebank shows it apart in the kernel before: 38 us.

**The shared stretches, forecast -136, measured -157.1.** Batch 0 gave 75.9 (forecast 67), batch 1 41.4 and batch 2 39.8 (34.6 each).
- The 38.4 us of TensorE work per batch [rows 2] held: its busy time fell by 40.2 in batch 1, 1.6 of it a half clock told of below.
- Table loads in batches 1 and 2 were forecast at 4.5 us each; onetable puts them at 2.0. Loads for three groups of the first expert are there as forecast: five ACT_TABLE_LOADs between 965 and 1005 us. I took 1.6 us a group from batch 0's slots 96 to 143, but 4.0 of those 25.3 us were another thing, so 1.3; and a short run of groups costs 0.7 each. That is 5 of the 21 us. In batch 0 four groups are left (eight loads between 691 and 723 us; I had counted three) and no such other thing, 3.2 us by slots 96 to 143, which makes the gain there 22.1 for 20.5.
- The 7.4 us of idle time in batch 0's first 48 slots was under the truth, and misread: by [rows 3] the excess of 12.0 over the same slots one batch later is 5.3 of busy time and 6.7 of idle time, not 4.6 and 7.4. It is now 1.0 (107.69 against 106.72), or 2.9 with the 2.0 of table loads in batch 1 set aside: 9.1 gained. few31 shows that the splits made about half of it: with 17 splits instead of 8 these slots take 4.6 us more again.
- Before, TensorE paused in slots 160 to 175 of each shared stretch for 1.9 us, for a low half (waited for at L847). These pauses, 5.7 us in three batches, are gone; I had not looked for them. In batches 0 and 1 they cost more than their length, since TensorE was at half clock behind them. In batch 1 nine expert matmuls took 3.69 us (from 1250.01), where the same nine took 2.10 behind the pause of batch 2 (from 1732.47). That is 1.6 us, the difference between 482.5 and 480.9; in batch 0 it is 1.7 (2.94 us for the nine, and 1.92 instead of 1.04 for the eight transposes behind them). The rest of the 21 us, some 4, is not followed piece by piece.

**Signs.** Stretches 443.97, 441.07, 441.08 and 331.68 against 453, 447, 446 and 331.7. Maxima 3.0 us apart in slots 26 to 53 (2.8), VectorE the commonest releaser of TensorE. The clock of slots 26 to 53 was 0.84, just under the 0.85 to 0.95 forecast. The chain of the tail without a split. Neither GpSimd nor a DMA was the commonest releaser; few31 confirms it for GpSimd. Rival 3 (shared stretches over 455) fell.

## What to carry to other kernels

Work moved from a full engine to a stretch where it idles is hidden only if its handoffs are hidden too: price such a stretch by the chain of waits in a slot, not by busy shares, and put each producer two slots ahead of its consumer (17 us here for one constant). List every buffer or bank that a change gives up to make room, one by one, each with the wait that it brings back; here the two that onebank takes away cost 38 us in the kernel before, the third 6, and banks idle at that time could have kept part of it (12 us). Before moving an operation, look at what the other engines do at its new place: the same split took 0.69 and 2.50 us. A semaphore wait on a DMA queue holds every load behind it: a store that waited eight slots longer brought TensorE a pause of 10.5 us.

## What the runs showed of the hardware

In five of the thirteen kernels (before, onebank, late8, onetable, onetable_b) ScalarE paused for 5.4 to 5.8 us behind the branch on the expert's number, at the second expert of batch 0. Timeline of ScalarE, first the kernel before, then onetable, which has no table load there:

```profile
559.33 1.28 ACT L984 ACT_TABLE_LOAD   x1 [5.41 <-issue]
```

```profile
695.02 1.02 ACT L1059 ACTIVATE p<-ps 128x1024 f32<-128x1024 f32 x1 [5.79 <-issue]
```

The chain of waits of onetable sets 5.71 of it behind the instruction of L1186, the branch. TensorE waited 2.95 us for it and took the next eight expert matmuls at half clock (3.36 us for 1.90), which makes most of the 4.7 us by which slots 96 to 111 were longer (44.65) than those of batch 1 in the kernel after (40.00). In the other eight kernels the pause was 0.2 us at the same place. The Trainium skill ("Runtime: NRT & Kernel Launch", section "Instruction fetch mechanics") says that a taken branch to a target which isn't among the fetched pages must wait for a DMA fetch. The traces agree. The profile marks some DMA queues as carrying instructions, and in all five kernels one packet of such a queue moved within the pause, 1 to 2 us before its end. In onetable, 688.8 to 694.95 us:

```profile
q1 hardware_dynamic: 353, 2.02, 91.6%
q14 instruction: 1, 0.01, 0.3%
```

In the other eight no packet of this queue moved in the 4 us from the start of the second expert; in after the last one before it moved at 682 to 683 us. Which engine's instructions the packet carries the profile doesn't say. The DMA engines were 92 to 96% busy during four of the pauses and 67% in late8's, so their load alone doesn't explain its length; what decides in which kernels the packet comes late stays open.

A table load is 1.28 us of ScalarE wherever it stands, but its price in time was 1.3 us per group (two loads) in a run of 16 groups, and 0.7 in a run of three. Why it differs is not shown.
